# Gated attention: a query block prepared in four separate steps, its first row splits and its row statistics on VectorE

**Profiler page.** How to read it: one execution, slowest core, us unless ns; L and a number is a source line. 1 busy time by engine, 2 the same in 40 slices (tenths; PEclk the granted TensorE clock), 3 DMA queues, 4 the chain that set the end, 5 groups by cost and what they waited for, 6 DMA issues and landing times. The chain is left out here.

```text
span 2350.6 us, 30094 instructions
## 1 busy us (share of the span) xinstructions
PE 2077.3 (88%) x10740; PEld 1187.2 (51%) x10740; DVE 1557.7 (66%) x1911; ACT 1392.7 (59%) x2120; POOL 646.7 (28%) x837
## 2 busy tenths in 40 slices
PE   5478999988999999668999999999999998589998
PEld 2357777766777777533333333232332333356665
DVE  4556666665666666578877877876766653576665
ACT  4346666666677777424556666667677766334443
POOL 3343222331232222351223301000000000047776
PEclk9699999999999999868999999999999999689999
DMA  3000000000000000010000000000000000186774
GB/s 83 1 1 1 0 1 1 1 1 1 1 1 0 1 1 1 13 31 15 11 14 18 8 11 15 1 8 3 6 8 8 8 8 8 38 190 162 173 170 105
DMA packets 40692, 66.11 MB, mean 28 GB/s; under 512 B 17091, under 2 KB 28003, under 8 KB 40547
## 3 DMA queue, kind: packets, MB, share of 16 engines
q1 hardware_dynamic: 39827, 64.09, 11.7%
q10 hardware_dynamic: 720, 0.13, 0.0%
HBM read 52.10 MB, written 2.36 MB: 23 GB/s over the span
## 5 line engine op out<-in xcount | busy, mean ns | idle before, releaser
L1490 DVE TENSOR_REDUCE ca.peaks<-ca.pM 128x2 f32<-128x1024 f32 (+3 forms) x576 | 628.0, 1132 | 251.4 <-PE ca.pM L1218 134.4
L1386 ACT ACTIVATE ca.probs<-ca.pS 128x512 f32<-128x512 f32 (+3 forms) x1152 | 591.1, 559 | 273.3 <-PE ca.pS L1237 199.9
L1237 PE MATMUL ca.pS<-ca.QT,ca.KT 99*128 99x512 bf16 (+3 forms) x1152 | 421.2, 371 | 34.5 <-ACT ca.probs L1386 30.2
L645 ACT ACTIVATE ga.attn<-ga.pS 128x1024 f32<-128x1024 f32 x256 | 262.9, 1027 | 273.9 <-PE ga.pS L547 147.1
L1218 PE MATMUL ca.pM<-ca.KT,ca.QT 96*128 96x512 bf16 (+3 forms) x1152 | 381.6, 371 | 30.6 <-DVE ca.peaks L1490 23.6
L783 DVE TENSOR_TENSOR ga.attn_lo<-ga.attn,ga.attn_hi 128x1024 fp32r<-128x1024 f32 x256 | 321.9, 1257 | 26.0 <-DVE ga.attn_hi L777 1.4
L1257 PE MATMUL ca.pO<-ca.probs,ca.VA 128*32 128x512 f32 (+3 forms) x2304 | 289.2, 574 | 0.0
L1237 PEld LDWEIGHTS ca.pS<-ca.QT,ca.KT 99*128 99x128 bf16 x1152 | 110.3, 97 | 345.1 <-ACT ca.probs L1386 310.1
L647 ACT ACTIVATE ga.attn<-ga.attn 128x1024 f32<-128x1024 f32 x256 | 271.5, 1061 | 8.1
L777 DVE CAST ga.attn_hi<-ga.attn 128x1024 fp32r<-128x1024 f32 x256 | 192.8, 753 | 114.5 <-ACT ga.attn L647 110.3
L560 PE MATMUL ga.pO<-ga.attn_hi,ga.Vhi 128*128 128x512 f32 x512 | 210.8, 412 | 59.2 <-DVE ga.attn_hi L777 59.1
(11 more groups left out here) (263 smaller groups left out, 2730.2 us busy)
## 6 DMA issues: line engine op xcount, KB each, us to landing
ex.wb<-wd SPq DMA_DIRECT2D x48, 320.0 KB, 10.0
ex.wb<-wd SPq DMA_DIRECT2D x24, 512.0 KB, 9.7
ex.wb<-wd SPq DMA_DIRECT2D x16, 448.0 KB
ex.wb<-wd SPq DMA_DIRECT2D x40, 128.0 KB
tok.x<-x SPq DMA_DIRECT2D x16, 256.0 KB, 8.7
ca.QT<-ca.QP SPq DMA_DIRECT2D x32, 96.0 KB, 2.3
ca.QT<-ca.QP SPq DMA_DIRECT2D x32, 64.0 KB, 2.0
out<-all.H SPq DMA_DIRECT2D x8, 256.0 KB, 2.8
```

The lines of the kernel that those rows point to most:

```text
L645: act.activation(attn[:, g % 2, :], banks, ACT.Relu).then_inc(relu_made, 1)
L1237: last = pe.matmul(pS[:, h % 2, q0:CH], KT[:, b, h // 2, (c * CT + t) * P:(c * CT + t + 1) * P], QT[:, n % 3, h, q0:CH], start=True, stop= ...
L1386: act.activation(probs[:, e % 2, hh, q0:CH], pS[:, hh % 2, q0:CH], ACT.Exp, scale=float(HD) ** -0.5).then_inc(probs_made, 1)
L1490: dve.tensor_reduce(peaks[:, t, 2 * k:2 * k + 2, c:c + 1].rearrange("p h c -> p (h c)"), pM[:, 2 * k:2 * k + 2, 0:keys], AX.X, ALU.max).th ...
```

**Old kernel.**

| | us |
|---|---|
| time, median of 3 runs (lowest to highest) | 2353.13 (2345.79 to 2356.82) |
| the profiled execution, its own time | 2352.42 |
| its span | 2350.6 |
| PE busy | 2077.3 (88%) |
| DVE busy | 1557.7 (66%) |
| ACT busy | 1392.7 (59%) |
| POOL busy | 646.7 (28%) |

**Reference program.**

```python
def _L0_attn_ref(x, g, W_uv, b_uv, gamma, beta, W_o, b_o):
    norm = jnp.linalg.norm(x, axis=-1, keepdims=True) * jax.lax.rsqrt(jnp.float32(d))
    xn = x / jnp.maximum(norm, EPS) * g
    uv = jax.nn.silu(jnp.einsum('bnd,de->bne', xn, W_uv) + b_uv)
    u = uv[..., :H]
    v = uv[..., H:2 * H]
    base = uv[..., 2 * H:]
    q = base * gamma[0] + beta[0]
    k = base * gamma[1] + beta[1]
    qk = jnp.einsum('bns,bms->bnm', q, k) * jax.lax.rsqrt(jnp.float32(S))
    attn = jnp.square(jax.nn.relu(qk))
    gated = u * jnp.einsum('bnm,bmh->bnh', attn, v)
    return jnp.einsum('bnh,hd->bnd', gated, W_o) + b_o
...
h = h + _L0_attn_ref(_layernorm(h, axis=-1), ...)
h = h + _L0_ffn_ref(_layernorm(h, axis=-1), ...)   # causal attention, then experts
```

**Change tried.** A query's preparation was two jobs in one tick: ScalarE took the projection, VectorE scaled it while ScalarE waited, ScalarE rounded it, VectorE took the rest. It becomes four jobs (`query`, `affine`, `high`, `low`) in four ticks, the first one tick earlier. The rest of the values (`Vlo`) becomes a job of the tick behind. The row statistics leave GpSimd, where they were chains of folding additions, for `bn_stats` on VectorE, one for each tile of 128 rows; the variances of all rows are made at the end of the stage. VectorE makes the splits of the first four chunks (from the same `XC` and `scale`), GpSimd makes the split of the weights, and the opening is put in another order.

```diff
+FIRST_ROWS = 4
+
+
 def gated_plan():
 
     last = BATCH * CHUNKS
     jobs = [[] for _ in range(ALL_PAIRS + 1)]
-    opening = [(None, [], [("split", 0), ("split", 1), ("rows", 0), ("base", 0), ("query", 0), ("rows", 1), ("value", 0),
-                           ("split", 2), ("base", 1), ("rows", 2)]),
-               (None, [0, 1], [("value", 1), ("base", 2), ("split", 3)]),
-               (None, [2], [])]
-    for i in range(CHUNKS - 3):
-        jobs[2 * i].append(("rows", i + 3))
-        jobs[2 * i + 1].append(("base", i + 3))
-        if i + 4 < CHUNKS:
-            jobs[2 * i].append(("split", i + 4))
+    opening = [(None, [], [("split", 0), ("split", 1), ("rows", 0), ("rows", 1), ("base", 0), ("query", 0), ("affine", 0),
+                           ("high", 0), ("low", 0), ("base", 1), ("bias", 0)]),
+               (None, [0], [("split", 2), ("rows", 2), ("value", 0)]),
+               (None, [1], [("split", 3), ("base", 2)]),
+               (None, [2], [("rest", 0), ("rows", 3), ("value", 1), ("split", 4)])]
+    jobs[0].append(("rest", 1))
+    for c in range(3, CHUNKS):
+        jobs[2 * c - 6].append(("base", c))
+        if c + 1 < CHUNKS:
+            jobs[2 * c - 6].append(("rows", c + 1))
+        if c + 2 < CHUNKS:
+            jobs[2 * c - 6].append(("split", c + 2))
     for c in range(2, CHUNKS):
         jobs[2 * c - 3].append(("value", c))
-    jobs[6].append(("add", 0))
+        jobs[2 * c - 2].append(("rest", c))
+    jobs[8].append(("add", 0))
     for c in range(CHUNKS):
         first = c * PAIRS
         at = 6 if c else PAIRS - 3
         jobs[first + at - 2].append(("split", CHUNKS + c))
         jobs[first + at].append(("rows", CHUNKS + c))
         jobs[first + at + 2].append(("base", CHUNKS + c))
-        jobs[(CHUNKS - 1) * PAIRS + 2 * c + 3].append(("value", CHUNKS + c))
+        value = (CHUNKS - 1) * PAIRS + 2 * c + 3
+        jobs[value].append(("value", CHUNKS + c))
+        jobs[value + 1].append(("rest", CHUNKS + c))
     jobs[(CHUNKS - 1) * PAIRS + 1].append(("add", 1))
     for n in range(last):
         jobs[n * PAIRS + 4].append(("gate", n))
         if n:
-            jobs[n * PAIRS - 8].append(("query", n))
+            for i, kind in enumerate(("query", "affine", "high", "low")):
+                jobs[n * PAIRS - 9 + i].append((kind, n))
             jobs[n * PAIRS + 3].append(("stats", n - 1))
     jobs[ALL_PAIRS].append(("stats", last - 1))
...
             def turn_rows(n):
                 turn_free(("rows", n))
-                pe.wait_ge(pair_made, ORDER["split"][n] + 1)
+                if n < FIRST_ROWS:
+                    pe.wait_ge(first_made, n + 1)
+                else:
+                    pe.wait_ge(pair_made, n - FIRST_ROWS + 1)
...
                 act.activation(q[:], bank(("query", n)), ACT.Silu, bias=bcol[:, 2:3]).then_inc(taken_by_act, 1)
+
+            def round_query(n):
                 act.wait_ge(q_made, n + 1)
                 if n >= 2:
                     act.wait_ge(scores_ready, (n - 1) * PAIRS)
...
             def split(n):
-                i = ORDER["split"][n]
+                i = n - FIRST_ROWS
                 if i:
                     pool.wait_ge(pair_made, i)
                 pool.tensor_tensor(xn[:], XC[:, tiles_of(n), :], bcast(scale[:, tiles_of(n)], 2, C), ALU.mult).then_inc(xn_made, 1)
-                if i >= 2:
-                    wait_ready(pool, ("rows", n - 2))
+                wait_ready(pool, ("rows", n - 2))
...
-            def fold(src):
-
-                width = C // 2
-                for i in range(FOLDS):
-                    out = sums[:].unsqueeze(2) if width == 1 else folded[:, :, 0:width]
-                    chain.then(pool.tensor_tensor(out, src[:, :, 0:width], src[:, :, width:2 * width], ALU.add))
-                    chain.ready()
-                    src, width = folded, width // 2
-
-            def stats(n):
-                tiles = tiles_of(n)
-                pool.wait_ge(h_made, n + 1)
-                chain.then(pool.tensor_copy(rows[:], H[:, tiles, :]))
-                chain.ready()
-                fold(rows)
-                chain.then(pool.tensor_scalar(mean[:], sums[:], 1.0 / C, None, ALU.mult))
-                chain.ready()
-                chain.then(pool.tensor_tensor(rows[:], rows[:], bcast(mean[:], 2, C), ALU.subtract))
-                chain.ready()
-                chain.then(pool.tensor_copy(XC[:, tiles, :], rows[:]))
-                chain.then(pool.tensor_tensor(square[:], rows[:], rows[:], ALU.mult))
-                chain.ready()
-                fold(square)
-                chain.then(pool.tensor_scalar(mean[:], sums[:], 1.0 / C, None, ALU.mult))
-                chain.ready()
-                chain.then(pool.tensor_copy(scale[:, tiles], mean[:]))
-                chain.ready()
-
             pool.wait_ge(weights.arrived, weights.count)
+            split_weights(pool, chain, wraw[:], whi[:], wlo[:])
+            chain.ready()
+            pool.sem_inc(split_done, 1)
             for now, ahead, jobs in PLAN:
                 for kind, n in jobs:
-                    if kind == "split":
+                    if kind == "split" and n >= FIRST_ROWS:
                         split(n)
                     elif kind == "base":
                         make_keys(n)
-                    elif kind == "stats":
-                        stats(n)
                     elif kind == "add":
...
-            split_weights(dve, chain, wraw[:], whi[:], wlo[:])
-            chain.ready()
-            dve.sem_inc(split_done, 1)
-            chain.then(dve.memset(onesraw[:], 1.0))
-            chain.then(dve.memset(bvraw[:], 0.0))
-            chain.ready()
-            chain.then(dve.tensor_copy(ones[:], onesraw[:]))
-            chain.then(dve.tensor_copy(bvrow[:], bvraw[:]))
-            chain.ready()
-            chain.then(dve.tensor_copy(bvrow[0:1, :], bv[0:1, :]))
-            chain.then(dve.tensor_copy(bvraw[32:33, :].bitcast(F32R), bv[32:33, :]))
-            chain.ready()
-            chain.then(dve.tensor_tensor(bvrow[32:33, :], bv[32:33, :], bvraw[32:33, :], ALU.subtract))
-            chain.ready()
-            dve.sem_inc(bias_made, 1)
+
+            def first_split(n):
+                chain.then(dve.tensor_tensor(xf[:], XC[:, tiles_of(n), :], bcast(scale[:, tiles_of(n)], 2, C), ALU.mult))
+                chain.ready()
+                if n >= 2:
+                    wait_ready(dve, ("rows", n - 2))
+                chain.then(dve.tensor_copy(pair[:, n % 2, :, 0:C].bitcast(F32R), xf[:]))
+                chain.ready()
+                dve.tensor_tensor(pair[:, n % 2, :, C:2 * C], xf[:], pair[:, n % 2, :, 0:C],
+                                  ALU.subtract).then_inc(first_made, 1)
+                dve.wait_ge(first_made, n + 1)
+
+            def make_bias():
+                chain.then(dve.memset(onesraw[:], 1.0))
+                chain.then(dve.memset(bvraw[:], 0.0))
+                chain.ready()
+                chain.then(dve.tensor_copy(ones[:], onesraw[:]))
+                chain.then(dve.tensor_copy(bvrow[:], bvraw[:]))
+                chain.ready()
+                chain.then(dve.tensor_copy(bvrow[0:1, :], bv[0:1, :]))
+                chain.then(dve.tensor_copy(bvraw[32:33, :].bitcast(F32R), bv[32:33, :]))
+                chain.ready()
+                chain.then(dve.tensor_tensor(bvrow[32:33, :], bv[32:33, :], bvraw[32:33, :], ALU.subtract))
+                chain.ready()
+                dve.sem_inc(bias_made, 1)
 
             def take_rows(n):
                 wait_ready(dve, ("rows", n))
                         wait_ready(dve, (kind, n - CHUNKS))
                 dve.tensor_copy(xT[:, n % CHUNKS, :], bank(("rows", n))).then_inc(taken_by_dve, 1)
 
-            def make_query(n):
+            def scale_query(n):
                 own = q[:]
                 wait_taken(dve, TURN["query", n])
                 dve.tensor_scalar(own, own, gb[:, 0:1], gb[:, 2:3], ALU.mult, ALU.add).then_inc(q_made, 1)
+
+            def query_rest(n):
                 dve.wait_ge(qhi_made, n + 1)
-                dve.tensor_tensor(qlo[:, n % 2, :], own, qhi[:, n % 2, :].bitcast(F32), ALU.subtract).then_inc(qlo_made, 1)
+                dve.tensor_tensor(qlo[:, n % 2, :], q[:], qhi[:, n % 2, :].bitcast(F32), ALU.subtract).then_inc(qlo_made, 1)
 
...
+            def stats(n):
+                tiles = tiles_of(n)
+                dve.wait_ge(h_made, n + 1)
+                for t in range(n * CT, (n + 1) * CT):
+                    last = dve.bn_stats(out=moments[:, t, :], in_=H[:, t, :])
+                last.then_inc(moments_made, 1)
+                dve.wait_ge(moments_made, n + 1)
+                dve.tensor_tensor(means[:, tiles], moments[:, tiles, 1], moments[:, tiles, 4], ALU.add).then_inc(means_made, 1)
+                dve.wait_ge(means_made, n + 1)
+                chain.then(dve.scalar_tensor_tensor(out=XC[:, tiles, :], in0=bcast(means[:, tiles], 2, C), scalar=-0.5,
```

(40 more changed lines are left out.)

**Outcome.** Faster: a run takes 4.2% less time than it did.

The changed kernel takes 2252.45 us (median of 4 runs, 2246.73 to 2255.46) beside 2350.61 us for the kernel before in the same comparison: ratio 0.9578, 95% interval 0.9545 to 0.9611.

A forecast was written before the change was run, and what follows sets the result against it. Gated attention was taken as bound by TensorE wherever fed, idling mostly for VectorE's split. Terms 40 + 9 + 8 + 4 - 5 = 56 us took 2353 to 2297 us, range 2265 to 2325 us.

The forecast's parts named there:

- this mechanism: Gated attention: VectorE waits 58.9 us in 15 query and 48.3 us in 13 value steps, making its splits for TensorE late.
- The forecast said 2 us: Query and value steps: pairs made ahead absorb some 2 us of each VectorE wait, 3.8 us less 2.1 us reaching TensorE.
- The waits don't vanish: Query and value steps: moved a tick behind their inputs, both VectorE waits, 58.9 and 48.3 us, should vanish.
- the sum: Whole kernel: 40 + 9 + 8 + 4 - 5 = 56 us won, from 2353 to 2297 us.
- 40 us of 56.3 us: Gated attention: 40 of 56.3 us of TensorE's waits for VectorE's split won; gates and bias addition still delay VectorE.
- 8 us more for the opening: Opening: first values stop delaying VectorE 3.7 us each and it splits first rows; 8 us won, estimated as two waits.
- booked 9 us: Gated attention, 860 us: less PE idling lifts the granted clock from 0.97 to 0.98, worth 9 us.
- charged 5 us: Block statistics on VectorE: some 2 us a query, mostly taken by slack; 5 us cost in all.
- credited 4 us behind the last block: Stage end: statistics on GpSimd take 977.92 to 985.14 us; on VectorE, with last variances, 3 us; 4 us won.
- The other side: Pair's split: VectorE's extra work delays it 2 to 3 us in 28 steps; about 2370 us; slower by over 0.5%: 0.03.

**Why the prediction was right in its cause and wrong in its size.**

**The main cause.** The changed kernel is 98 us faster mainly because VectorE no longer stands in a query or value step until ScalarE has made a result of the same tick. Its splits reach TensorE in time, so TensorE idles less, and its clock falls less often. The forecast had this mechanism. Putting the query's four jobs back in one tick of the changed kernel cost 67 us, putting the rest of the values back in the values' tick 21 us, and putting the statistics back on GpSimd, a separate cause, 12 us; together 100 us of a measured 98 us. These medians come from separate comparisons, whose kernels before took 2356.1 and 2350.6 us; by the ratios the three cost 62, 18 and 8 us of 99 us, and in the profiled executions, up to the normed input, 66.5, 19.8 and 13.3 us of 100.4 us. So their order and rough size stand, and a single one is good to some 5 us. In the kernel before, the query in four ticks alone took the time from 2356.1 to 2290.7 us.

**What the pairs made ahead hide.** In a late block of the kernel before, VectorE stood 3.99 us for the query, then scaled it, waited 0.70 us for the rounding and took the rest, 5.9 us in all; TensorE then idled 2.13 us, so the pairs made ahead hide nearly 4 us of such a step. The forecast said 2 us, since it took the first wait alone, 3.8 us on average, for the whole step.

**Where VectorE's wait comes from.** The forecast called for each step to move behind its input by a tick, and that is the point: on one list of ticks, VectorE reaches a tick's jobs earlier than ScalarE does. The likely reason, by program order, is that ScalarE first has the scores of a pair three ahead; no run changed that distance. With the query taken early but rounding and rest still in one tick, VectorE waited 43.2 us in 15 steps for the rounding, and the kernel took 2302.3 us. With only the rest a tick further back it took 2255.1 us, as good as the changed kernel. The waits don't vanish, as the forecast had it: with a tick between, VectorE still waits 1.3 us for the query and 1.2 us for the rounding in a late block. That is about the 3.99 us of before less one tick of 2.8 us, and the pairs made ahead hide it.

**The step that failed: the sizes in the sum.** The forecast counted 40 us of 56.3 us of TensorE's waits as won, on the ground that gates and the bias addition would still delay VectorE. They hardly do. It booked 8 us more for the opening. Between the first scores and the last gate TensorE's wait for VectorE's split fell from 59.1 us to 5.4 us, and all its idle time from 74.8 to 12.3 us, 62.4 us. So this part was 14 us too small. (In the profiled executions the whole is 62.4 us of idle time, 29.5 us of busy time, 3.3 us of an earlier start and 5.2 us behind the last gate, 100.4 us.)

**The busy time was the larger miss.** The forecast supposed that the clock goes from 0.97 to 0.98 over the stage and booked 9 us. It gave no reason for the 0.98. The clock went from 0.96 to 0.99 over the blocks, worth some 20 us by my estimate from the clock of every 2 us. Together with matmuls that run longer just behind a wait at full clock, for which the sum had no term, TensorE's busy time fell by 29.5 us (804.69 to 775.18 us). What shows that this too is mostly the waits' doing: with the query's jobs back in one tick, on the same matmuls, busy time rose again by 22.5 us. A stretch of idle time can be paid twice. In two neighbouring blocks with the same wait of 2.13 us, one took 48.28 us and the other, where matmuls of 0.39 us took 0.63 us behind the wait, 49.88 us. What decides which wait is followed by a fall isn't settled here.

**The opening.** 8 us were booked. The first block fell from 97.0 to 81.9 us and began 3.3 us earlier. With the values' rest back in its old tick (from the third chunk on) the first block was 9.9 us longer, and with the query's jobs joined 6.0 us longer, which together is about the whole fall of 15.1 us. But the two don't simply add: the query in four ticks alone, in the kernel before, shortened the first block by only 2.1 us. The new order and VectorE's first splits were not tried alone, so what they won isn't known.

**The statistics.** The forecast charged 5 us for them on VectorE and credited 4 us behind the last block. The charge was wrong in sign. Four `bn_stats` take 0.60 us, all of a block's statistics on VectorE 1.2 us, and a block that has them there is no longer than TensorE's own work, 45.44 us. Behind the last gate 5.2 us were won (10.2 to 5.0 us), and 8 us more in the blocks, which are part of the idle and busy time counted above: on GpSimd the statistics stood ahead of the row split of the next chunk, for which TensorE waited 9.5 us in 8 waits instead of 3.3 us in 2. The forecast had no term for this queue.

**The other side.** The forecast's way to a slower kernel, that VectorE's added work delays the splits as the old waits did, didn't happen. VectorE is busy 583 us instead of 567 us over the blocks, but in short pieces; in a late block it has on average 0.75 us free in each pair (45.44 less 33.45 us, over 16 pairs).

**Behind the stage.** From the normed input on the profiled executions took 1364.9 us before and 1368.0 us after. The six variants lie between 1364.0 and 1367.4 us there with the same instructions, so I read the 3 us as scatter.

**What to carry to other kernels.**

When several engines walk one list of steps, don't ask only whether a result has time to be made; ask where each engine stands in the list. An engine that runs ahead should not take, in a step, what a later one makes in that same step; moving that one handover by a step was worth 47 of the 98 us here (2302.3 to 2255.1 us). And price a wait of TensorE with the clock that it may cost: compare blocks at full clock with blocks in which it fell, not the mean.

**What the runs showed of the hardware.**

One block of the changed kernel is still long, 51.93 us beside 46.6 us. The timelines of VectorE and GpSimd in it, then the same two engines in the first block, and last VectorE's cast of the same block in the kernel before:

```profile
443.54 5.02 DVE L779 CAST ga.attn_hi<-ga.attn 128x1024 fp32r<-128x1024 f32 x1
...
443.03 4.98 POOL L720 TENSOR_TENSOR all.H<-all.H,gw.bo 128x2048 f32<-128x2048 f32 x1
...
156.48 5.09 DVE L767 TENSOR_TENSOR ga.qlo<-ga.q,ga.qhi 128x512 fp32r<-128x512 f32 x1
...
155.89 5.14 POOL L720 TENSOR_TENSOR all.H<-all.H,gw.bo 128x2048 f32<-128x2048 f32 x1
...
493.42 4.98 DVE L777 CAST ga.attn_hi<-ga.attn 128x1024 fp32r<-128x1024 f32 x1
```

VectorE's cast, 0.69 us in nearly all other pairs, is stretched to 5.02 us and ends at 448.56 us, half a microsecond behind GpSimd's bias addition (448.01 us). By the Trainium skill, "SBUF — State Buffer", section "Who interferes with whom": the pair of ports that the two engines share is held by one of them for a whole instruction and the other fully blocks. The trace agrees: the cast ends 0.55 us behind the addition, close to its own usual length. In the first block the other bias addition does the same to VectorE's subtraction, 5.09 us instead of 0.69 us. TensorE waits 3.4 us for the long cast, and its clock falls (0.97 over the block). One long GpSimd instruction can thus do what 12.5 us of short ones, in a late block, didn't: delay TensorE. The kernel before has the same stretched cast, so this loss is one that the change left in place; no run took it away.

TensorE's granted clock fell from 1.00 to 0.50 some 1.5 us behind a wait of 2.13 us in some blocks and not in others with the same wait; it was back at 1.00 some 3 us later.
